# Two-layer graph network with expert and quantised FFNs: late node tiles aggregated in the first program, the last feature chunks and the dense layer in one program, another order of steps at the wide blocks

**Trace summary.** One profiled execution on the slowest core, in us unless ns is written; L12 is line 12 of the kernel. 1 busy time (PEld: TensorE's weight loads), 2 busy tenths in 40 slices (PEclk: granted clock), 3 DMA queues, 4 the chain that ended last, 5 costly groups with the idle time before them and its releaser, 6 DMA issues. The chain is left out here.

```text
span 943.8 us, 13650 instructions
## 1 busy us (share of the span) xinstructions
PE 793.3 (84%) x4007; PEld 600.8 (64%) x4008; DVE 604.7 (64%) x1183; ACT 324.7 (34%) x502; POOL 178.3 (19%) x185
## 2 busy tenths in 40 slices
PE   3878886895999999999978979968999579988396
PEld 1444443464776767777655768856777469987274
DVE  8999898743347857574656222147888764748663
ACT  0999797210213122021165264031000032136510
POOL 0343343043102222120200000002334300220000
PEclk9999899997989899898968989988999789999599
DMA  1455554533000000000210040040000002000032
GB/s 36 90 84 111 123 82 66 131 94 128 1 1 0 0 0 0 0 1 0 74 63 1 1 178 1 0 136 21 1 0 0 0 1 68 0 1 1 1 111 106
DMA packets 24215, 40.40 MB, mean 43 GB/s; under 512 B 7580, under 2 KB 14329, under 8 KB 24175
## 3 DMA queue, kind: packets, MB, share of 16 engines
q1 hardware_dynamic: 19153, 26.17, 8.5%
q0 software_dynamic: 3072, 8.39, 6.4%
q10 hardware_dynamic: 1950, 5.33, 1.7%
HBM read 23.18 MB, written 8.33 MB: 33 GB/s over the span
## 5 line engine op out<-in xcount | busy, mean ns | idle before, releaser
L813 PE MATMUL B<-right,left 125*128 (+2 forms) x417 | 90.4, 356 | 16.8 <-DVE right L506 8.4
L382 POOL DMA_DIRECT2D totals<-block_out x64 | 56.0, 1004 | 114.0 <-DMA totals<-block_out 64.7
L506 DVE TENSOR_SCALAR right<-iota_h,record 125x1250 f16 (+1 forms) x139 | 75.7, 545 | 0.0
L1511 PE MATMUL Z<-W1h,agh 128*125 128x512 f32 x160 | 65.3, 408 | 12.1 <-DVE W1l L1594 8.1
L813 PEld LDWEIGHTS B<-right,left 125*128 (+1 forms) x417 | 37.8, 100 | 53.2 <-issue 20.7
L2040 PE MATMUL H<-qT_high,guT_high 128*128 128x250 f32 (+1 forms) x240 | 68.9, 287 | 1.6 <-DVE qT_low L1710 1.6
L905 PE MATMUL Y<-WT_high,xT_high 128*125 128x512 f32 x160 | 67.9, 424 | 0.0
L2040 PE MATMUL H<-qT_high,guT_low 128*128 128x250 f32 (+1 forms) x240 | 67.3, 280 | 0.0
L2040 PE MATMUL H<-qT_low,guT_high 128*128 128x250 f32 (+1 forms) x240 | 67.2, 280 | 0.0
L905 PE MATMUL Y<-WT_high,xT_low 128*125 128x512 f32 x160 | 65.9, 412 | 0.0
L905 PE MATMUL Y<-WT_low,xT_high 128*125 128x512 f32 x160 | 65.3, 408 | 0.0
(11 more groups left out here) (257 smaller groups left out, 1814.8 us busy)
## 6 DMA issues: line engine op xcount, KB each, us to landing
totals<-block_out POOLq DMA_DIRECT2D x64, 128.0 KB, 4.0
out<-X SPq DMA_DIRECT2D x20, 250.0 KB
ct_dram<-ct_stage ACTq DMA_DIRECT2D x10, 312.5 KB
w1raw<-in_L_gnn_W SPq DMA_DIRECT2D x6, 512.0 KB, 3.9
X<-in_x SPq DMA_DIRECT2D x6, 500.0 KB
X<-in_x ACTq DMA_DIRECT2D x4, 500.0 KB
CT<-ct_dram SPq DMA_DIRECT2D x2, 937.5 KB
GU<-in_L_ffn_w_gate SPq DMA_DIRECT2D x1, 1536.0 KB, 8.3
```

Of the source, the lines that this page charges most:

```text
L382: pool.dma_start(totals[lanes, par], block_out[32 * part - 32:32 * part, q], accum_op=ALU.add).then_inc(added_up[par][q], 16)
L506: return dve.tensor_scalar(right[odd][:, slot, :].rearrange("p a d -> p (a d)"), iota_h[0:P, 0:N], record[:, bass.ds(t, 1), 1:2].rearrange ...
L813: ins = pe.matmul(out[:, at:at + size], lhs, right[odd][:, slot, at:at + size].rearrange("p a d -> p (a d)"), start=start, stop=stop)
L1511: ins = pe.matmul(Z[part][0:P, :], (agh, agl)[a][:, s, k, :], (W1h, W1l)[b][:, k, 512 * half:512 * half + 512], start=(k == 0 and n == 0), ...
```

**Starting point.**

- median of 3 runs: 949.32 us
- the profiled execution: its own time, its span in the profile: 945.62 us, 943.8 us
- TensorE (PE) busy: 793.3 us, 84% of the span
- VectorE (DVE) busy: 604.7 us, 64%
- ScalarE (ACT), GpSimd (POOL) busy: 324.7 us, 178.3 us
- mean granted TensorE clock: 0.92 of full speed

**Computes.**

```python
# x: 1250 x 1024 nodes; src, dst: 21250 edges with self loops; edge_weight: one per edge
x = x + layernorm(x) @ W.T + bias          # W[dst, src] += edge_weight, a 1024 x 1024 matrix built
                                           # from the edges
x = x + moe_ffn(layernorm(x))              # encoder 1024->256, 64-wide code, top 2 of 8 experts, decoder
deg = segment_sum(ones, dst); dinv = rsqrt(deg)
h = layernorm(x) @ W1                      # W1 1024 x 1024
x = x + relu(segment_sum(h[src] * dinv[src] * dinv[dst], dst) + b)
x = x + quantised_gated_ffn(layernorm(x))  # 4-bit weights in blocks of 32, 16-bit activations, 384 wide
```

**Patch.** Tiles 8 and 9 of chunks 0 to 3 are aggregated at the end of the first program, in two alternating sets of PSUM banks; chunk 4's operands are prepared there too. `second_gnn` takes the place of three programs: it aggregates chunks 4 to 7, the last one column group by column group, and goes on to the dense layer. W1 comes as a whole into SBUF (four loads at the program's start), and is split into high and low parts during the last chunk; the dense layer's first pair is done tile by tile. The FFN's weights are loaded after the aggregation; the six chunks of them are dequantised one for each of tiles 2 to 7 (one per pair, and one ahead, before). The test for large degrees moves from the prologue to the end of the first program. At the wide blocks the transposes and evacuations stand in another order. The buffers of the FFN lie at other places. Core of the diff:

```diff
-            return (Y[0], Y[1], TR[0])[c]
+        LATE = range(AHEAD_TILES, TILES)
+
+        def early_bank(c, n):
+
+
+            return ((Y[0], Y[1], TR[0]), (F[0], F[1], TR[1]))[c % 2][n]
+
+        def late_slot(f, i):
...
@@ build_and_layer0, vector engine
+            def ahead_remainder():
+
+                dve.wait_ge(early_high_ready, AHEAD + 2)
+                dve.tensor_tensor(ahead_low[:, :, :], ahead_value[:, :, :], ahead_high[:, :, :].bitcast(F32), ALU.subtract
+                                  ).then_inc(early_low_ready, 1)
+
+            def add_late(f):
+
+                for n, (at, size) in enumerate(COLUMNS):
+                    dve.wait_ge(early_ready, 3 * (AHEAD + f) + n + 1)
+                    dve.wait_ge(early_taken, 3 * f + n + 1)
+                    dve.tensor_tensor(AG[:, f, at:at + size], early_bank(f, n)[:, 0:size], AG[:, f, at:at + size], ALU.add
+                                      ).then_inc(late_taken, 1)
 
...
+            dve.wait_ge(deg_turned, 1)
+            last_step(dve.tensor_reduce(most_parts[:, :], DP[0][0:1, 0:P], AX.X, ALU.max))
+            last_step(dve.tensor_scalar(most_parts[:, :], most_parts[:, :], 0.5 + float(COUNT_PART), None, ALU.is_gt))
+            last_step(dve.tensor_scalar(most_parts[:, :], most_parts[:, :], 1.0, None, ALU.add))
+            last_step(dve.tensor_copy(passes[:, :], most_parts[:, :]))
+            early_remainder(AHEAD)
+            ahead_remainder()
+            for f in range(AHEAD):
+                add_late(f)
...
@@ tensor engine, wide blocks and prologue
-            pe.wait_ge(evacuated, 3 * (WCH - 1) + 2)
+            build_wide(NARROW, 0)
+            turn_counts(last, 1, there=NARROW + 2)
+            pe.wait_ge(evacuated, 3 * WCH + 2)
             turn(0, 1, (0, 1))
-            pe.sem_inc(middle_free, 1)
-            build_wide(NARROW, 0)
-            pe.wait_ge(tr_free[0], 2)
-            turn_counts(last, 1)
-            pe.wait_ge(evacuated, 3 * WCH + 2)
+            build_wide(NARROW + 1, 1)
             turn(0, 1, (2, 3))
-            build_wide(NARROW + 1, 1)
 
             def prologue():
                 pe.wait_ge(w_split, WCH + 2)
                 pe.wait_ge(block_copied, BANDS + 1)
                 for part in range(4):
-                    gnn(0, part)
+                    gnn(0, part, by_banks=(part == 0))
                     if part < WIDE:
                         turn_counts(last + 1, part, there=BANDS + 1 + part)
                 pe.wait_ge(block_copied, BANDS + 2)
                 pe.wait_ge(evacuated, 3 * CHUNKS + 2)
-                pe.wait_ge(deg_found, 1)
-                pe.transpose(F[0][0:1, 0:P], deg_most[:, :], ident[0:P, 0:P]).then_inc(deg_turned, 1)
...
+            def early_products(c, columns, pairs_of):
+
+                n, (at, size) = columns
+                for i, slot in pairs_of:
+                    row = CTf[:, i, :, :].rearrange("p c d -> p (c d)")[:, at:at + size]
+                    for part in (early_high, early_low):
+                        ins = pe.matmul(early_bank(c, n)[:, 0:size], part[min(c, AHEAD) % 2][:, slot, :], row,
+                                        start=(i == pairs_of[0][0] and part is early_high),
+                                        stop=(i == pairs_of[-1][0] and part is early_low))
+                ins.then_inc(early_ready, 1)
...
                 pe.wait_ge(early_low_ready, c + 1)
-                for n, (at, size) in enumerate(COLUMNS):
-                    pe.wait_ge(early_taken, 3 * c + n + 1)
-                    for i in range(AHEAD_TILES):
-                        row = CTf[:, i, :, :].rearrange("p c d -> p (c d)")[:, at:at + size]
-                        for part in (early_high, early_low):
-                            ins = pe.matmul(early_bank(n)[:, 0:size], part[c % 2][:, i, :], row,
-                                            start=(i == 0 and part is early_high),
-                                            stop=(i == AHEAD_TILES - 1 and part is early_low))
-                    ins.then_inc(early_ready, 1)
+                for columns in enumerate(COLUMNS):
+                    if c >= 2:
+                        pe.wait_ge(early_taken, 3 * (c - 2) + columns[0] + 1)
+                    early_products(c, columns, [(i, i) for i in range(AHEAD_TILES)])
+                if c == 1:
+                    pe.wait_ge(dec_free, 4 * PAIRS + 2)
+                    pe.wait_ge(deg_found, 1)
+                    pe.transpose(DP[0][0:1, 0:P], deg_most[:, :], ident[0:P, 0:P]).then_inc(deg_turned, 1)
+            pe.wait_ge(early_low_ready, AHEAD + 1)
+            for f in range(AHEAD):
+                for columns in enumerate(COLUMNS):
+                    if f < 2:
+                        pe.wait_ge(early_taken, 3 * (AHEAD + f - 2) + columns[0] + 1)
+                    else:
+                        pe.wait_ge(late_taken, 3 * (f - 2) + columns[0] + 1)
+                    early_products(AHEAD + f, columns, [(i, late_slot(f, i)) for i in LATE])
 
         @block.scalar
         def _(act):
...
@@ second_gnn: replaces aggregate, aggregate_rest and layer1_gnn
+            w1 = w_layer1.rearrange("(k p) d -> p k d", p=128)
+            for n, sem in enumerate(w1_in):
+                sp.dma_start(w1raw[:, 2 * n:2 * n + 2, :], w1[:, 2 * n:2 * n + 2]).then_inc(sem, 16)
             sp.dma_start(biasr[:, :], bias1.rearrange("(a n) -> a n", a=1).broadcast_to([P, D])).then_inc(bias_in, 16)
-            w1 = w_layer1.rearrange("(k p) d -> p k d", p=128)
-            for k in range(RAW, KD):
...
+            pool.memset(AG[:, F0:KD, :], 0.0).then_inc(cleared, 1)
...
+            for f in range(F0, KD):
+                if f > F0:
+                    pe.wait_ge(low_ready, f - F0)
+                if f >= F0 + 2:
+                    pe.wait_ge(agg_done, f - F0 - 1)
+                if f < FL:
+                    chunk_products(pe, A[f % 2], *slot(f), CTf).then_inc(agg_ready, 1)
+                    continue
+                for first, size in COLUMNS:
+                    for i in range(TILES):
+                        row = CTf[:, i, :, :].rearrange("p c d -> p (c d)")[:, first:first + size]
+                        for n, part in enumerate(slot(f)):
+                            ins = pe.matmul(A[f % 2][:, first:first + size], part[:, i, :], row,
+                                            start=(i == 0 and n == 0), stop=(i == TILES - 1 and n == 1))
+                    ins.then_inc(agg_ready, 1)
 
...
+            for s in range(2):
+                pe.wait_ge(ag_split, s + 1)
+                if s == 1:
+                    pe.wait_ge(agg_done, WHOLE)
+                for k in range(KD):
+                    if s == 0:
+                        pe.wait_ge(w1_split, k + 1)
+                    for half in range(2):
+                        ins = products(2 * s + half, k)
+                        if k == KD - 1:
+                            ins.then_inc(z_ready, 1)
             with pe.Fori(1, PAIRS) as g:
...
+            act.wait_ge(agg_ready, WHOLE)
+            act.wait_ge(low_ready, WHOLE)
+            for k in range(3):
+                high_weights(k)
+            act.wait_ge(agg_done, WHOLE + 1)
             high(0, 0)
+            for k in range(3, FREED):
+                high_weights(k)
+            act.wait_ge(agg_ready, WHOLE + 3)
+            high_weights(FREED)
             high(1, 1)
-            for k in range(KD):
-                if k >= RAW:
-                    act.wait_ge(raw_in[k % RAW], 16 * (k // RAW))
-                act.activation(W1h[:, k], w1raw[:, k % RAW], ACT.Identity).then_inc(w1_high, 1)
+            for k in range(FREED + 1, KD):
+                high_weights(k)
             with act.Fori(0, LAST) as g:
...
+            for f in range(F0 + 1, KD):
+                remainder(f)
+                take(f - 1)
+            for k in range(3):
+                low_weights(k)
+            take(FL, 0)
+            dve.wait_ge(agg_done, WHOLE + 1)
+            low(0, 0)
+            for k in range(3, FREED):
+                low_weights(k)
+            take(FL, 1)
+            take(FL, 2)
+            low_weights(FREED)
+            low(1, 1)
+            for k in range(FREED + 1, KD):
+                low_weights(k)
+            step = Steps(dve, steps, 0)
+            dve.wait_ge(bias_in, 16)
+            dve.wait_ge(zeroed, 2)
+            dve.wait_ge(agg_done, WHOLE + 3)
...
+            for g in range(PAIRS):
                 for s in range(2):
                     i = 2 * g + s
+                    m = CHUNKS_OF.get((g, s))
                     t = tile_of(X, i)
                     dense(g, s)
+                    if g < LAST:
                         low(i + 2, s)
+                    dve.wait_ge(z_free, 4 * g + 2 * s + 2 + 4)
                     step(dve.scalar_tensor_tensor(t, z[:, s], 0.0, t, ALU.max, ALU.add))
                     for half in range(2):
```

(158 more changed lines are left out.)

247 lines of the change are left out of this document (84 added, 163 removed).

**Predicted.** TensorE was taken to bound the kernel where the change acts. Waits 22 us, less 3, plus 6 for the clock, 4 for the prologue and 2 for the wide blocks: 31 of 949.3 us; with 1 or 2 us lag, 920 us, range 911 to 932.

**After the run.** New time over old: 0.9554, so faster.

The kernel after takes 906.38 us (median of 4 runs, 904.55 to 907.53) against 948.42 us before (4 runs): ratio 0.9554, 95% interval 0.9523 to 0.9585, so 42 us less, against 29 us forecast and outside the range on its fast side. The profiled execution took 907.53 us, its span is 905.7 us, 38.1 us under the span before.

The account below looks back on a forecast made before the run.

Parts of the forecast that it names:

- The waits go: At TensorE's hand-overs between programs: waits of 6.3, 7.9, 4.0 and 3.6 us disappear, 22 us in sum.
- the new program's start: At the one remaining hand-over between programs: a register load and a branch, charged 3 us back.
- 6 us of slow products saved: At four gaps around hand-overs and dense start: products slowed by a low granted clock speed up, saving 6 us.
- That the clock's part can be added to the waits' part: At the hand-overs: the gain is removed idle time plus what the clock loses after it, 25 us after the charge.
- VectorE's lag: In the dense loop: six dequantisations load VectorE to TensorE's pace or above; lag stays within spare banks, 1 or 2 us.
- The feared other side: Dense tiles take some 14 us instead of 11, plus a start stall: 30 plus 5 us lost, near 953 us; slower, 0.02.
- The prologue, 4 us: In the prologue: most of the 4.1 us degree wait goes, the 5.8 us normalised-pair wait stays; 4 us gained.
- the wide blocks, 2 us: At the wide blocks, paced by VectorE's one-hots: the new order gives perhaps 2 us.
- the forecast's main mechanism: TensorE, idle almost only at program hand-overs between 507 and 725 us, gains that idle time and the clock lost after it.
- sum of 31 us: Over the whole kernel: 25 us from hand-overs and clock, 4 us prologue, 2 us wide blocks, of 949.3 us.
- the hand-over's charge: At the one remaining hand-over: 3 us charged back for a register load and a branch.

**Why the time fell by more than was forecast.**

Forecast: 920 us, 911 to 932; measured: 906.38 us, from 948.42.
The main cause of the result is that TensorE no longer stops where the aggregation hands over to its next part and to the dense layer. From the first aggregated chunk to the last dense product the kernel takes 205.8 us instead of 235.6: 29.8 of the 38.1 us between the two profiled spans. Undoing four parts of the change there (the operands of the last two tiles made ahead, W1's split under the last chunk, tile 0's buffer freed early, the second set of banks) cost the kernel about 26 us again: 15.8 us of waits and 8.2 us of slower products in that stage.

- *The waits go, 22 us, less 3 us for the new program's start.* Right: TensorE's idle time in the stage went from 21.95 to 1.76 us, 20.2 us less. What is left is the start, 1.8 us, a little less than was charged.
- *6 us of slow products saved.* This term of the sum was mis-sized: the same products take 9.6 us less (213.65 to 204.04 us busy), as the granted clock is 1.00 throughout instead of 0.95 on the mean. Before, the products ran slow behind four of TensorE's five waits, and each time it cost 1.6 to 2.7 us, 8.4 us together (the same products timed with the clock up); 6 us had charged about 1.5 us for each of four. It was taken from the mean clock of two windows and not from the products' own busy time. With one wait of 5.9 us put back alone, the stage grew by 9.8 us; with one of 3.7 us, by 5.4 us. The Trainium skill ("TensorE: Matmul & The Clock Gate", section "HAM oscillation — how this bites in real kernels") reckons the cost of low clock as the low time times the missing share of the clock; by that, as an estimate, a mean clock of 0.95 over 235.6 us costs 11.8 us. The trace agrees in kind and is lower, 9.6 us, as some of the low time fell into the waits themselves: from 550 to 555 us, where no product ran, the granted clock was 0.87.
- *That the clock's part can be added to the waits' part.* It holds for removing a wait, not for the clock alone. With filler products in the three long waits of the kernel before, the clock stayed at 1.00 there and the kernel took the same time (ratio 0.9993, 0.9971 to 1.0014). TensorE, faster, met VectorE: a new wait of 1.9 us for a bank, and the second dense pair started 29.0 us behind the first in place of 28.9. VectorE in turn had waited 3.9 us for ScalarE at the one place and 2.1 us for GpSimd at the other. So the change earned both parts because it also moved those engines' steps out of the way: the split of W1 under the last chunk, one dequantisation less ahead of the first pair, tile 0 finished half a pair sooner (which of these counts most wasn't tried). With the four parts undone in the kernel after and filler added there, 4.2 of 8.2 us came back.
- *VectorE's lag costs 1 or 2 us at the end of the dense layer.* Wrong in sign. TensorE waited 7.8 us instead of 9.7 for the last maxima. Before, the last tile's chain on VectorE held the rounding of a chunk of weights (two steps of 0.69 us); now tiles 8 and 9 have none, which makes the chain 0.7 us shorter. The other 1.2 us are VectorE's wait for TensorE's sequencer at the start of the last program, before and after (all six profiles with the new programs show 0.5, both with the old ones 1.7; why stays open):

```profile
DVE big L1745 <- PEq L1436: 1.7, 1, 1.7
DVE big L1782 <- PEq L1347: 0.5, 1, 0.5
```

Nor did the six dequantisations load VectorE to TensorE's pace: it was busy 74.4 of 87 us in the loop, 0.86, about as before (54.9 of 63, 0.87), and TensorE had no idle time from 613 to 700 us, at 11.1 us for a tile. The feared other side, 14 us for each dense tile, is ruled out by that.
- *The prologue, 4 us, and the wide blocks, 2 us.* Close: 3.9 us and 1.3 us in the profiled executions, 1.1 us of it lost again in the pairs. But they aren't independent. In the three profiles where VectorE waits for the degrees they come at 222.4 to 224.5 us. With that wait put back alone the first L0 product started at 192.3 us instead of 194.0 before, and the second norm's transposes at 231.0 us, against 230.2: the earlier start from the wide blocks bought nothing by itself, and the wait cost 6.3 us, not 4.1.
- *The stores at the end, which the sum put at nothing without a reason:* the span ends 5.3 us after the last product instead of 9.4, 4.1 us. The six profiles with the new programs show 5.3 to 6.6 us, the two with the old ones (with and without filler) 9.4 and 9.3 us. The last store is issued 1.0 us behind the last product in both. The DMA view from 890 us (before) and 856 us (after) to the end, in 40 slices:

```profile
GB/s 0 0 0 0 32 86 124 100 124 123 97 115 99 111 106 117 114 117 105 114 124 112 105 115 124 120 109 124 121 123 118 124 124 120 121 114 117 56 52 8
```

```profile
GB/s 0 0 0 0 0 66 93 134 121 120 128 128 121 128 120 123 123 125 116 125 121 116 125 126 125 125 116 125 121 125 126 121 126 128 125 126 116 125 121 8
```

Before, the 20 stores run at 97 to 124 GB/s and trail off at 52 to 56; after, at 116 to 128 or more to the end. While the rate trails off, the busy share of the 16 DMA engines falls with it, from 0.3 to 0.1, so fewer of them are at work. What in the change does it (the FFN's buffers lie elsewhere, W1's loads have another size) wasn't tried, and stays open.

The medians differ by 42 us and the profiled spans by 38.1. The other 4 us are the scatter of single executions: the one profiled before took 945.62 us, 2.8 under its median, and the one after 907.53 us, 1.2 over it.

So the forecast's main mechanism was right, and its sum of 31 us fell short at the slow products (3.6 us), the hand-over's charge (1.2 us), VectorE's lag (1.9 us gained where 1 or 2 were given away) and the stores (4.1 us), which were no term of it. None of these alone brings 920 us under 911, the range's lower end; together they do, less some 4 us lost in other stretches and with the 4 us of scatter on top. The stores, the largest of them, have no cause shown.

**What to carry to other kernels.**

Price a wait of TensorE at the wait plus the slower products behind it, and take those from the busy time of the same products in and out of such stretches: here waits of 3.7 and 5.9 us cost 5.4 and 9.8 us. Short waits of 1.8 us were followed by slow products in one case and not in the next, so their price is a range. Keeping the clock up by filler is worth little where another engine's chain of steps is close behind; that chain has to move too. And a step that waits for a load whose arrival doesn't move turns a gain ahead of it into idle time, so it is moved first.

**What the runs showed of the hardware.**

- Filler products kept the granted clock at 1.00: 24 of 125x128 by 125x512 in a wait of 6.3 us, 36 bf16 products of 256 columns (4.1 us) in one of 7.9 us. The kernel before was no faster for it; the kernel with four parts undone was, by 4.2 us in the stage.
- Two waits of the same 1.78 us, 12.7 us apart in the kernel before, had different products behind them. The 32 products of 512 columns behind the second took 7.50 us, at a clock of 1.00; behind the first they took 9.14 us, and the clock from 518.3 to 527.4 us was 0.81:

```profile
518.30 9.14 PE L1039 MATMUL Y<-CTf,early 125*128 125x512 f32 x32 [1.78 <-ACT AG L1145]
531.00 7.50 PE L1039 MATMUL Y<-CTf,early 125*128 125x512 f32 x32 [1.78 <-ACT AG L1145]
```
- Ending one program and starting the next, with a register load and a branch on TensorE, cost it 1.8 us, with VectorE done 0.6 us behind its last product.
- GpSimd's clear of 128x5000 fp32 at that start took 4.28 us, to 554.1 us, and delayed nothing: VectorE first adds into that buffer at 562.6 us, when the first chunk's products are done.
- The same 20 stores of 250 KB were done 5.3 to 6.6 us behind the last product in six profiles and 9.3 to 9.4 us in two, with the same code for them.
